# A Mamba-style scan: who forms the low half of the turned delta*x

## Chip, core and metric

The kernel runs on one core of a Trainium2 chip. The metric is device time in microseconds: one launch from start to end, as the median of several runs. In the text PE is TensorE, DVE is VectorE, ACT is ScalarE, POOL is GpSimd and SP is the engine that issues most DMAs.

## What is computed

The reference is a two-layer decoder: attention, quantized experts and a sparse gated network in layer 0; a selective scan (Mamba), a context attention and a mixture of experts in layer 1. The change lies in the selective scan:

```python
A = -jnp.exp(A_log)                                   # (512, 16)
delta = jax.nn.softplus(x @ W_d1.T @ W_d2.T + b_d2)   # (4, 256, 512)
Bt = x @ W_Bm.T
Ct = x @ W_Cm.T
def step(h, inp):
    x_t, d_t, b_t, c_t = inp
    h = jnp.exp(d_t[:, :, None] * A) * h + (d_t * x_t)[:, :, None] * b_t[:, None, :]
    y = jnp.einsum('ben,bn->be', h, c_t)
    return (h, y)
_, ys = jax.lax.scan(step, h0, xs)
```

There are 4 batches, 256 steps of time, 512 channels (4 blocks of 128) and 16 states a channel.

## The kernel before

The scan walks over 16 *slots*, one for each batch b and channel block e; the code calls a slot's number `p` or `slot`. Each slot has four *units*, q = 0 to 3, of four states each, 64 units in all, numbered k. For a unit

- ACT makes the decays exp(delta*A) of the four states (`decays`, tile `m_decay`, three buffers);
- PE makes the inputs delta*x*B of the four states with eight matmuls into a PSUM bank (`inputs`, tile `m_u`, two buffers, L1908). The stationary operand is delta*x turned so that time lies on the partitions (tile `m_dxT`); the moving one is a diagonal arrangement of B (`m_b_diag`);
- DVE runs four scans over 256 steps (`scans`, L1871, tile `m_h`, six buffers);
- POOL multiplies the four results with C (L1839), in place;
- PE sums over the states with identity matmuls on 64x64 tiles of the array (`sums`, L1933), four units later.

Once a slot PE also adds x*D (`skip`, L1919, at q = 0), joins the two halves of the sums (`whole`, L1941, at q = 1), and in slots 5, 6, 9, 10, 13 and 14 multiplies with half of the output weights (`out_product`, L1948, at q = 3). DVE then gates the sums (L1855) and adds the output product to the residual (L1861).

The turned delta*x is needed in two fp32r halves that together hold an f32: `high`, rounded, and the rest. It is prepared three slots ahead (`AHEAD`), by methods of the class `Keep`:

1. `product` (POOL, L1700): delta*x of a slot, into a part of the buffer that the traces call `XN`.
2. `repeat` (ACT, L1707): the same, each half twice.
3. `turn` (PE, L1717, at q = 2): four 128x128 transposes against the identity into the PSUM bank `TP` (`m_dxT_ps`).
4. `high` (ACT, L1724): copies the bank into the fp32r tile `m_dxT[..., 0, :]`.
5. `low` (DVE, L1728, after the scans of q = 3): bank minus `high`, into `m_dxT[..., 1, :]`.

The next `turn` waits until `low` has read the bank (semaphore `low_r`). Slots 0 to 2 are prepared in the stage before (`scan_inputs`) in bank `m_d_ps`, slots 3 to 15 in the scan, so there are thirteen of each step in it. Every engine's order is written out by hand, as a loop over k in the function `scan`; an engine waits in order, on semaphores.

Of the kernel before, what the change touches and what calls it, by code (L numbers as in the profile page):

```python
# [20 lines left out]
F32R = mybir.dt.float32r  # L21
ALU = mybir.AluOpType
ACT = mybir.ActivationFunctionType
AX = mybir.AxisListType

P = 128
# [9 lines left out]
KE = EI // P  # L36
# [10 lines left out]
NBLK = S // TB  # L47
# [14 lines left out]
class Count:  # L62
# [4 lines left out]
    def __init__(self, sem, per, lanes=1):  # L67
        self.sem, self.steps, self.per = sem, per, per * lanes
# [1591 lines left out]
class Keep:  # L1660


    def __init__(self, ctx, nc, nm, w, diag):
        self.nm, self.diag = nm, diag
        sb, _ = buffers(ctx, nc)
        self.x2, self.gate = sb("m_x2T", [P, KE, T]), sb("m_gateT", [P, KE, T])
        self.delta = sb("m_deltaT", [P, KE, T])
        self.A = sb("m_A", [P, KE * NS])
        self.skip = sb("m_skip_diag", [P, KE, P])
        n = NS // NQ  # L1670
        rows = sb("m_C", [P, 2, 2, n, S])
        third = w["m_wide"][0][:, :, :, :].rearrange("p a k e -> p (a k e)").rearrange("p (q n t) -> p q n t", q=2, n=n)
        self.C = [rows[:, 0, :, :, :], rows[:, 1, :, :, :], third]
        self.bT = sb("m_bT", [P, B, NQ, NBLK, n])
        self.ST = sb("m_dxT", [P, KE, NBLK, 2, P], F32R)
        room = nm.XN[:, :, :, :].rearrange("p b h f -> p (b h f)")
        self.dx = room[:, 0:2 * S].rearrange("p (r t) -> p r t", r=2)
        self.twice = room[:, 2 * S:6 * S].rearrange("p (r k g t) -> p r k g t", r=2, k=NBLK, g=2)
        self.dx_r, self.twice_r, self.high_r, self.low_r, self.tp_r = (
            nc.alloc_semaphore(f"m_{n}") for n in ("dx_r", "dx_twice", "dxT_high", "dxT_low", "dxT_ps_r"))  # L1680
        self.c_in = [nc.alloc_semaphore(f"m_c_in{i}") for i in range(3)]
        self.M = sb("m_b_diag", [P, 2, NQ, NBLK, TB * n], F32R)
        self.m_in = [[nc.alloc_semaphore(f"m_diag_in{i}_{q}") for q in range(NQ)] for i in range(2)]
        self.bc = sb("m_bcT", [2 * NS, T])
        self.bc_out = nc.alloc_semaphore("m_bc_out")
        self.c_dram = nc.dram_tensor("c_scratch", (NS, T), F32, kind="Internal").ap()
# [24 lines left out]
    def turn(self, eng, p, TP):  # L1711

        eng.wait_ge(self.twice_r, p + 1)
        if p:
            eng.wait_ge(self.low_r, p)
        for k in range(NBLK):
            mm = eng.transpose(TP[:, k * P:(k + 1) * P], self.twice[:, p % 2, k, :, :].rearrange("p g t -> p (g t)"),  # L1717
                               self.nm.ident[:, :])
        mm.then_inc(self.tp_r, 1)

    def high(self, eng, p, TP):

        eng.wait_ge(self.tp_r, p + 1)
        eng.activation(self.ST[:, p % KE, :, 0, :], TP[:, :].rearrange("p (k e) -> p k e", k=NBLK), ACT.Copy).then_inc(self.high_r, 1)  # L1724

    def low(self, eng, p, TP):
        eng.wait_ge(self.high_r, p + 1)
# [12 lines left out]
def scan(nc, nm, w, dram, keep):  # L1740
# [8 lines left out]
    with ExitStack() as ctx:  # L1749
        sb, ps = buffers(ctx, nc)  # L1750
        NN = NS // NQ
        UNITS, SLOTS, PAIRS = B * KE * NQ, B * KE, B * KE * NQ // 2
        NB, ND, LAG, AHEAD = 6, 3, 4, 3
# [5 lines left out]
        U = [ps(f"m_u{n}", 2) for n in range(2)]  # L1759
        YA, YB, TP = [ps(f"m_y{n}") for n in range(2)], ps("m_y_crossed"), ps("m_dxT_ps")  # L1760
        y_crossed = sb("m_y_crossed_sb", [P, 2, S])
        swap = sb("m_swap", [P, P])
        Y, O = ([bank[:, n * S:(n + 1) * S] for bank in YA] for n in range(2))
        LAST_O = [U[0][:, n * 2 * S:n * 2 * S + S] for n in range(TT)]
        sem = lambda n: nm.sems.new(n)
# [2 lines left out]
        part_r, whole_r, swapped = (sem(f"m_{n}") for n in ("y_part_r", "y_whole_r", "y_swap_r"))  # L1768
# [20 lines left out]
        @block.scalar  # L1789
        def _(eng):  # L1790
            def high(p):

                if p >= KE:
                    eng.wait_ge(u_r, NQ * (p - KE) + NQ)
                keep.high(eng, p, TP)

            def decays(k):
                b, e, q = at(k)
                if k >= ND:
                    eng.wait_ge(h_r, k - ND + 1)  # L1800
                for n in range(NN):
                    s = e * NS + q * NN + n
                    a = eng.activation(dec[:, k % ND, n, :], keep.delta[:, e, b * S:(b + 1) * S], ACT.Exp, scale=keep.A[:, s:s + 1])  # L1803
                a.then_inc(dec_r, 1)

            def parts(slot):

                eng.wait_ge(y_r, NQ * slot + NQ)
                if slot >= 2:
                    eng.wait_ge(whole_r, slot - 1)  # L1810
                eng.activation(y_crossed[:, slot % 2, :], YB[:, 0:S], ACT.Copy).then_inc(part_r, 1)  # L1811

            decays(0)
            for n in range(2):
                op = eng.activation(swap[:, n * P // 2:(n + 1) * P // 2], nm.ident[:, (1 - n) * P // 2:(2 - n) * P // 2], ACT.Copy)
            op.then_inc(swapped, 1)
            for k in range(1, 3):
                decays(k)
            for k in range(3, UNITS):
                slot, q = (k - 3) // NQ, (k - 3) % NQ  # L1820
                if q == 0 and slot + AHEAD < SLOTS:
                    keep.repeat(eng, slot + AHEAD)
                if q == 2 and slot + AHEAD < SLOTS:
                    high(slot + AHEAD)
                decays(k)
                if k % NQ == 1 and k // NQ >= 2:
                    parts(k // NQ - 2)
            parts(SLOTS - 2)
            parts(SLOTS - 1)
# [18 lines left out]
        @block.vector  # L1848
        def _(eng):
            def gated(slot):  # L1850
                b, e = slot // KE, slot % KE
                eng.wait_ge(whole_r, slot + 1)
                if e == 0 and b >= 2:
                    eng.wait_ge(o_r, TT * (b - 1))
                eng.tensor_tensor(yT[:, b % 2, e, :], Y[slot % 2], keep.gate[:, e, b * S:(b + 1) * S],  # L1855
                                  ALU.mult).then_inc(yT_r, 1)

            def add(b, h):
                eng.wait_ge(o_r, TT * b + h + 1)
                o = O[(KE - 1 + h) % 2] if b < B - 1 else LAST_O[h]  # L1860
                eng.tensor_tensor(nm.X[:, b, h, :], nm.X[:, b, h, :], o, ALU.add).then_inc(x_r, 1)  # L1861

            def scans(k):
                b, e, q = at(k)
                eng.wait_ge(dec_r, k + 1)
                eng.wait_ge(u_r, k + 1)
                if k >= NB:
                    eng.wait_ge(y_r, k - NB + 1)
                inputs = U[k % 2][:, :].rearrange("p (t n) -> p n t", n=NN)
                for n in range(NN):  # L1870
                    h = eng.tensor_tensor_scan(hb[:, k % NB, n, :], dec[:, k % ND, n, :], inputs[:, n, :], 0.0, ALU.mult, ALU.add)  # L1871
                h.then_inc(h_r, 1)

            for k in range(UNITS):
                slot, q = k // NQ, k % NQ
                scans(k)
                if q == 3 and slot + AHEAD < SLOTS:
                    keep.low(eng, slot + AHEAD, TP)
                if q == 1 and slot >= 2:
                    gated(slot - 2)  # L1880
                if q == 3 and slot > KE and slot % KE in (1, 2):
                    add(slot // KE - 1, slot % KE - 1)
            gated(SLOTS - 2)
            gated(SLOTS - 1)
            for b in range(B - 1):
                eng.wait_ge(x_r, TT * (b + 1))
                nm.statistics(eng, 4, b)
            for h in range(TT):
                add(B - 1, h)
            eng.wait_ge(x_r, TT * B)  # L1890
            nm.statistics(eng, 4, B - 1)

        @block.tensor
        def _(eng):
# [58 lines left out]
            for k in range(UNITS + LAG + 2):  # L1953
                slot, q = k // NQ, k % NQ
                if k < UNITS:
                    inputs(k)
                if LAG <= k < UNITS + LAG:
                    if (k - LAG) % NQ == 0:
                        skip((k - LAG) // NQ)
                    sums(k - LAG)  # L1960
                if q == 1 and slot >= 2:
                    whole(slot - 2)
                if q == 2 and slot + AHEAD < SLOTS:
                    keep.turn(eng, slot + AHEAD, TP)
                if q == 3 and KE < slot < SLOTS and slot % KE in (1, 2):
                    h = slot % KE - 1
                    out_product(slot // KE - 1, h, O[slot % 2])
# [546 lines left out]
```

## Time and profile before

| what | value |
|---|---|
| median of 3 runs | 840.87 us (840.38 to 841.74) |
| the profiled execution | 839.56 us, its span 837.8 us |
| busy in the span: PE, PE weight loads | 730.3 us (87%), 584.6 us (70%) |
| busy in the span: DVE, ACT, POOL | 533.3 (64%), 418.2 (50%), 339.1 us (40%) |
| the 256 scans (L1871) | 152.3 us busy, mean of one 665 ns |
| the 64 multiplies with C (L1839) | 113.4 + 37.8 us busy, mean of one some 2.38 us |
| mean granted clock of PE | 0.937 |

A busy share is over the whole span, in which stages with different limits follow one another. The scan begins at about 370 us and its last scans end at about 543 us. A row of the timeline gives the start, how long the instructions of that row took from the first one's start to the last one's end, the engine, the line, the operation, output and inputs by the program's names, and how many instructions lie in it. Instructions of one engine overlap at their ends, so what one costs is the time from its start to the start of the next.

### The profile page before, as it was taken

The page shows a single profiled execution, that of the slowest core. Times are in us where ns is not written, and L with a number is a line of the kernel's source. Part 1 is how long each engine was busy: PE and PEld are TensorE (multiplying, and loading weights), DVE is VectorE, ACT ScalarE, POOL GpSimd, SP SyncE. Part 2 cuts the span into 40 slices and gives each one's busy share as a digit, 9 for nine tenths or more (in the row PEclk, how much of TensorE's full clock was granted, in tenths as well). Part 3 has the DMA queues.
Part 4 walks back from the last instruction along what each step waited for, and adds up shares of the span by engine and source line. Part 5 has one row for each costly group of instructions (what it writes and reads, how often), then busy time and mean ns, then how long its engine had stood idle before and what let it go on. Part 6 is the DMA issues. An engine that isn't in the chain of part 4 may idle for free. (4 is left out here: it accounts for less than half of the span.)

```text
span 837.8 us, 14687 instructions
## 1 busy us (share of the span) xinstructions
PE 730.3 (87%) x5232; PEld 584.6 (70%) x5232; DVE 533.3 (64%) x1061; ACT 418.2 (50%) x865; POOL 339.1 (40%) x238
## 2 busy tenths in 40 slices
PE   5889998554999679729999999987899999999997
PEld 4667776353888655226777777756788888888886
DVE  5755554756677687549999999856534444444443
ACT  3534454674354155668777777443433333333331
POOL 2610030311044412109998989821133333333432
PEclk9989999676899879958999999999799999999999
DMA  9940000000000000566261701001133434334311
GB/s 330 346 167 2 1 2 2 0 2 0 1 1 1 1 1 1 107 114 141 43 160 35 169 23 31 1 1 58 57 102 108 111 103 116 108 111 110 109 44 51
DMA packets 32132, 60.09 MB, mean 72 GB/s; under 512 B 11147, under 2 KB 20619, under 8 KB 30924
## 3 DMA queue, kind: packets, MB, share of 16 engines
q1 hardware_dynamic: 32076, 59.35, 25.5%
q8 instruction: 34, 0.56, 0.3%
q14 instruction: 22, 0.18, 0.1%
HBM read 57.96 MB, written 9.78 MB: 81 GB/s over the span
## 5 line engine op out<-in xcount | busy, mean ns | idle before, releaser
L1871 DVE TENSOR_TENSOR_SCAN m_h<-m_decay,m_u 128x256 f32<-128x256 f32 x256 | 152.3, 665 | 13.3 <-ACT m_decay L1803 8.0
L1803 ACT ACTIVATE m_decay<-m_deltaT,m_A 128x256 f32<-128x256 f32 x256 | 109.1, 497 | 39.4 <-DVE m_h L1871 39.3
L2193 POOL TENSOR_TENSOR e_act<-e_gated,e_share_rows 128x512 f32<-128x512 f32 x48 | 78.8, 1643 | 121.8 <-DVE e_gated L2362 121.8
L1839 POOL TENSOR_TENSOR m_h<-m_h,m_C 128x1024 f32<-128x1024 f32 x48 | 113.4, 2384 | 34.2 <-DVE m_h L1871 34.2
L2362 DVE TENSOR_TENSOR e_gated<-e_silu,e_up 128x512 f32<-128x512 f32 x56 | 38.5, 688 | 108.4 <-ACT e_silu L2327 81.4
L1908 PE MATMUL m_u<-m_b_diag,m_dxT 128*128 128x256 f32 x512 | 82.2, 306 | 5.9 <-PEq L1264 4.0
L2327 ACT ACTIVATE e_silu<-e_gate 128x512 f32<-128x512 f32 x56 | 33.6, 600 | 101.8 <-PE e_gate L280 101.8
L1908 PEld LDWEIGHTS m_u<-m_b_diag,m_dxT 128*128 128x128 f32 x512 | 69.4, 198 | 18.4 <-issue 13.5
L1933 PE MATMUL m_y<-m_h,identity 64*64 64x256 f32 x512 | 69.6, 392 | 0.3 <-ACT m_y_crossed_sb L1811 0.2
L1933 PE MATMUL m_y_crossed<-m_h,identity 64*64 64x256 f32 x512 | 69.6, 392 | 0.0
L280 PE MATMUL e_out<-e_weights_high,e_act_high 128*128 128x256 f32 x224 | 63.5, 283 | 0.8 <-DVE e_act_low L2398 0.8
L280 PE MATMUL e_out<-e_weights_high,e_act_low 128*128 128x256 f32 x224 | 63.5, 283 | 0.0
L280 PE MATMUL e_out<-e_weights_low,e_act_high 128*128 128x256 f32 x224 | 63.5, 283 | 0.0
L670 DVE TENSOR_REDUCE a_neg_max<-a_scores 128x2 f32<-128x512 f32 x64 | 41.2, 686 | 25.5 <-PE a_scores L497 25.5
L2284 ACT ACTIVATE e_weights_high<-e_weights 128x768 fp32r<-128x768 f32 x28 | 23.7, 846 | 56.9 <-PE e_out L280 43.2
L280 PE MATMUL e_gate<-e_x_high,e_weights_high 128*128 128x512 f32 x112 | 45.1, 403 | 2.9 <-DVE e_weights_low L2354 2.9
L2354 DVE TENSOR_TENSOR e_weights_low<-e_weights,e_weights_high 128x768 fp32r<-128x768 f32 x28 | 27.2, 972 | 31.2 <-ACT e_weights_high L2284 31.2
L1122 POOL TENSOR_TENSOR s_kept_low<-s_kept,s_kept_high 128x512 fp32r<-128x512 f32 x16 | 25.2, 1606 | 50.4 <-ACT s_kept_high L1177 50.4
L1933 PEld LDWEIGHTS m_y<-m_h,identity 64*64 64x64 f32 x512 | 30.7, 133 | 21.2 <-issue 4.3
L280 PEld LDWEIGHTS e_out<-e_weights_high,e_act_high 128*128 128x128 f32 x224 | 43.0, 192 | 3.4 <-DVE e_act_low L2398 1.3
L280 PE MATMUL e_gate<-e_x_low,e_weights_high 128*128 128x512 f32 x112 | 44.7, 399 | 0.0
L280 PE MATMUL e_up<-e_x_high,e_weights_high 128*128 128x512 f32 x112 | 44.5, 398 | 0.0
(371 smaller groups left out, 1908.0 us busy)
## 6 DMA issues: line engine op xcount, KB each, us to landing
e_weights<-in_experts SPq DMA_DIRECT2D x28, 384.0 KB, 4.2
diag_scratch<-in_zeros SPq DMA_DIRECT2D x8, 1025.0 KB, 24.2
m_b_diag<-diag_scratch SPq DMA_DIRECT2D x32, 256.0 KB, 10.4
m_C<-c_scratch SPq DMA_DIRECT2D x6, 1024.0 KB, 9.6
e_share_rows<-share_scratch SPq DMA_DIRECT2D x16, 384.0 KB, 3.8
e_share_rows<-share_scratch SPq DMA_DIRECT2D x16, 256.0 KB, 3.9
m_wide<-c_scratch SPq DMA_DIRECT2D x2, 1024.0 KB, 11.9
e_share_rows<-share_scratch SPq DMA_DIRECT2D x16, 128.0 KB, 3.3
```

The source lines that it names most:

```text
L280: mm = eng.matmul(out, a, b, start=(start and s == 0), stop=(stop and s == len(parts) - 1), skip_group_check=True)
L670: op = eng.tensor_reduce(nmax[:, step % 2, :, 32 * (2 * pair + a)], SC[:, a * 512:(a + 1) * 512].rearrange("p (h t) -> p h t", h=TT), AX.X ...
L1122: eng.tensor_tensor(HL[:, q % 2, j, :], HS[:, j, :], HH[:, q % 2, j, :].bitcast(F32), ALU.subtract).then_inc(hl_r, 1)
L1803: a = eng.activation(dec[:, k % ND, n, :], keep.delta[:, e, b * S:(b + 1) * S], ACT.Exp, scale=keep.A[:, s:s + 1])
L1839: eng.tensor_tensor(hb[:, k % NB, :, :], hb[:, k % NB, :, :], keep.C[m % 3][:, q % 2, :, :], ALU.mult).then_inc(p_r, 1)
L1871: h = eng.tensor_tensor_scan(hb[:, k % NB, n, :], dec[:, k % ND, n, :], inputs[:, n, :], 0.0, ALU.mult, ALU.add)
L1908: mm = eng.matmul(U[k % 2][:, t * TB * NN:(t + 1) * TB * NN], ST[:, e, t, a, :], M[:, b % 2, q, t, :], start=(a == 0), stop=(a == 1))
L1933: mm = eng.matmul(bank[out, 0:S], nm.ident[rows, rows], hb[rows, k % NB, n, :], start=(q == 0 and n == 1), stop=(q == NQ - 1 and n == NN - ...
L2193: eng.tensor_tensor(AC[:, h, :], GU[:, h, :], rows, ALU.mult).then_inc(ac_r.sem, 1)
L2327: eng.activation(SG[:, u % 2, :], GP[u % 2][:, :], ACT.Silu).then_inc(si.sem, 1)
L2354: eng.tensor_tensor(WL[:, r % RING, :], W[:, r % RING, :], WH[:, r % RING, :].bitcast(F32), ALU.subtract)\
L2362: eng.tensor_tensor(GU[:, u % 2, :], SG[:, u % 2, :], UP[u % 2][:, :], ALU.mult).then_inc(gu_r.sem, 1)
```

## The change

- `turn` calls four plain matmuls with the turned operand as the stationary one and the identity as the moving one, where it called four transposes; together they are one accumulation group of the bank.
- A new tile `m_minus_identity` (fp32r) is made by ACT at the start of the scan.
- New `rest` (PE, L1731 in the changed code): one matmul of 512 columns adds minus-identity times `high` into the same bank, at q = 0 of the next slot. It waits for `high`.
- New `rest_out` (ACT, L1737): copies the bank into `m_dxT[..., 1, :]` and raises `low_r`. It stands between `high` of that slot and the next `repeat`, ahead of the decays of one more unit, and waits for `rest`.
- The thirteen `low` on DVE in the scan go. The three of the stage before stay.

```diff
+        self.rest_r = nc.alloc_semaphore("m_dxT_rest")
...
         for k in range(NBLK):
-            mm = eng.transpose(TP[:, k * P:(k + 1) * P], self.twice[:, p % 2, k, :, :].rearrange("p g t -> p (g t)"),
-                               self.nm.ident[:, :])
+            turned = self.twice[:, p % 2, k, :, :].rearrange("p g t -> p (g t)")
+            mm = eng.matmul(TP[:, k * P:(k + 1) * P], turned, self.nm.ident[:, :], start=(k == 0), stop=(k == NBLK - 1),
+                            skip_group_check=True)
         mm.then_inc(self.tp_r, 1)
...
+    def rest(self, eng, p, TP, minus):
+
+        eng.wait_ge(self.high_r, p + 1)
+        eng.matmul(TP[:, :], minus[:, :], self.ST[:, p % KE, :, 0, :], start=False, stop=True,
+                   skip_group_check=True).then_inc(self.rest_r, 1)
+
+    def rest_out(self, eng, p, TP):
+
+        eng.wait_ge(self.rest_r, p - 2)
+        eng.activation(self.ST[:, p % KE, :, 1, :], TP[:, :].rearrange("p (k e) -> p k e", k=NBLK), ACT.Copy).then_inc(self.low_r, 1)
...
-            op.then_inc(swapped, 1)
+            eng.activation(minus[:, :], nm.ident[:, :], ACT.Copy, scale=-1.0).then_inc(swapped, 1)
...
+                if q == 3 and slot + AHEAD < SLOTS:
+                    keep.rest_out(eng, slot + AHEAD, TP)
                 decays(k)
...
                 scans(k)
-                if q == 3 and slot + AHEAD < SLOTS:
-                    keep.low(eng, slot + AHEAD, TP)
...
+                if q == 0 and 0 < slot <= SLOTS - AHEAD:
+                    if slot == 1:
+                        eng.wait_ge(swapped, 1)
+                    keep.rest(eng, slot - 1 + AHEAD, TP, minus)
```

PE at q = 0 of a slot, before: `skip` (L1919), the sums of a unit (L1933) and the inputs of the next unit (L1908).

```order
L1919 MATMUL m_y0<-m_x2T,m_skip_diag 128x256
L1933 MATMUL m_y0<-m_h,identity 64x256 x2
L1933 MATMUL m_y_crossed<-m_h,identity 64x256 x2
L1933 MATMUL m_y0<-m_h,identity 64x256 x2
L1933 MATMUL m_y_crossed<-m_h,identity 64x256 x2
L1908 MATMUL m_u1<-m_b_diag,m_dxT 128x256 x8
```

The same place after; the lines have moved by 13.

```order
L1932 MATMUL m_y0<-m_x2T,m_skip_diag 128x256
L1946 MATMUL m_y0<-m_h,identity 64x256 x2
L1946 MATMUL m_y_crossed<-m_h,identity 64x256 x2
L1946 MATMUL m_y0<-m_h,identity 64x256 x2
L1946 MATMUL m_y_crossed<-m_h,identity 64x256 x2
L1731 MATMUL m_dxT_ps<-m_dxT,m_minus_identity 128x512
L1921 MATMUL m_u1<-m_b_diag,m_dxT 128x256 x8
```

The matmul L1731 now stands between the sums and the inputs.

ACT from the start of the scan through the first slot's preparation, before: decays (L1803), the swapped identity (L1815), `repeat` (L1707) and `high` (L1724).

```order
L1803 ACTIVATE m_decay<-m_deltaT,m_A 128x256 x4
L1815 ACTIVATE m_swap<-identity 128x64 x2
L1803 ACTIVATE m_decay<-m_deltaT,m_A 128x256 x8
L1707 ACTIVATE XN<-XN 128x512
L1803 ACTIVATE m_decay<-m_deltaT,m_A 128x256 x8
L1724 ACTIVATE m_dxT<-m_dxT_ps 128x4x128
L1803 ACTIVATE m_decay<-m_deltaT,m_A 128x256 x8
L1707 ACTIVATE XN<-XN 128x512
```

The same stretch after.

```order
L1816 ACTIVATE m_decay<-m_deltaT,m_A 128x256 x4
L1828 ACTIVATE m_swap<-identity 128x64 x2
L1829 ACTIVATE m_minus_identity<-identity 128x128
L1816 ACTIVATE m_decay<-m_deltaT,m_A 128x256 x8
L1708 ACTIVATE XN<-XN 128x512
L1816 ACTIVATE m_decay<-m_deltaT,m_A 128x256 x8
L1726 ACTIVATE m_dxT<-m_dxT_ps 128x4x128
L1816 ACTIVATE m_decay<-m_deltaT,m_A 128x256 x4
L1737 ACTIVATE m_dxT<-m_dxT_ps 128x4x128
L1816 ACTIVATE m_decay<-m_deltaT,m_A 128x256 x4
L1708 ACTIVATE XN<-XN 128x512
```

The negated identity (L1829) comes in ahead of the second group of decays, and the copy of the rest (L1737) parts the decays between `high` and `repeat`.

## Rows read from the trace of the kernel before

**Rows 1.** Busy time by stretch: PE, PEld, DVE, ACT, POOL, clock, DMA, GB/s.

```profile
402.00:413.00 11.00, 11.00 (x117) 8.18 (x114) 11.00 (x21) 8.93 (x23) 11.00 (x7) 1.00 0.02 7
```

**Rows 2.** Timeline of DVE, the first scans of slots 2 and 3.

```profile
394.10 4.72 DVE L1871 TENSOR_TENSOR_SCAN m_h<-m_decay,m_u 128x256 f32<-128x256 f32 x8
...
404.27 4.72 DVE L1871 TENSOR_TENSOR_SCAN m_h<-m_decay,m_u 128x256 f32<-128x256 f32 x8
```

**Rows 3.** Timeline of POOL, from a slot's first multiply to the next one's.

```profile
402.04 9.46 POOL L1839 TENSOR_TENSOR m_h<-m_h,m_C 128x1024 f32<-128x1024 f32 x4
...
412.14 4.73 POOL L1839 TENSOR_TENSOR m_h<-m_h,m_C 128x1024 f32<-128x1024 f32 x2
```

**Rows 4.** Timeline of PE: inputs of slot 2, then of slot 3's units, its turn.

```profile
392.04 1.22 PE L1908 MATMUL m_u<-m_b_diag,m_dxT 128*128 128x256 f32 x8
...
401.98 1.22 PE L1908 MATMUL m_u<-m_b_diag,m_dxT 128*128 128x256 f32 x8
...
404.59 1.21 PE L1908 MATMUL m_u<-m_b_diag,m_dxT 128*128 128x256 f32 x8
...
409.36 0.66 PE L1717 MATMUL m_dxT_ps<-identity,XN 128*128 128x128 f32 x4
409.77 1.19 PE L1908 MATMUL m_u<-m_b_diag,m_dxT 128*128 128x256 f32 x8
...
411.92 1.22 PE L1908 MATMUL m_u<-m_b_diag,m_dxT 128*128 128x256 f32 x8
```

**Rows 5.** Timeline of PE: an output product, inputs of slot 13, inputs of unit 61.

```profile
444.31 1.99 PE L1948 MATMUL m_y<-m_out,xnT 128*128 128x256 f32 x8
445.95 1.30 PE L1908 MATMUL m_u<-m_b_diag,m_dxT 128*128 128x256 f32 x8
...
509.49 1.22 PE L1908 MATMUL m_u<-m_b_diag,m_dxT 128*128 128x256 f32 x8
...
534.81 1.21 PE L1908 MATMUL m_u<-m_b_diag,m_dxT 128*128 128x256 f32 x8
```

**Rows 6.** The tile m_dxT_ps: instructions, durations in ns (least, median, most), first and last start.

```profile
L1717 PE MATMUL m_dxT_ps<-identity,XN x52: 272/273/332, 377.5 to 507.3; 128*128 128x128 f32 x52
L1724 ACT ACTIVATE m_dxT<-m_dxT_ps x13: 573/575/602, 380.6 to 508.0; 128x512 fp32r<-128x512 f32 x13
L1728 DVE TENSOR_TENSOR m_dxT<-m_dxT_ps,m_dxT x13: 664/667/668, 382.8 to 511.2; 128x512 fp32r<-128x512 f32 x13
```

**Rows 7.** Groups of PE over the span: busy us, mean ns, idle before.

```profile
L1908 PE MATMUL m_u<-m_b_diag,m_dxT 128*128 128x256 f32 x512 | 82.2, 306 | 5.9 <-PEq L1264 4.0 <-DVE m_h L1871 1.8
...
L1919 PE MATMUL m_y<-m_x2T,m_skip_diag 128*128 128x256 f32 x32 | 10.3, 405 | 0.3 <-DVE X L1861 0.2
```

**Rows 8.** Timeline of PE in the expert stage: plain f32 128x128, fp32r 128x512.

```profile
593.41 1.95 PE L2216 MATMUL e_out<-identity,e_share 128*128 128x128 f32 x16
595.12 0.49 PE L280 MATMUL e_gate<-e_x_high,e_weights_high 128*128 128x512 f32 x1
...
595.68 0.40 PE L280 MATMUL e_gate<-e_x_high,e_weights_low 128*128 128x512 f32 x1
595.91 0.40 PE L280 MATMUL e_gate<-e_x_high,e_weights_high 128*128 128x512 f32 x1
```

**Rows 9.** Timeline of PE: the first turn of the scan and what follows.

```profile
377.52 0.67 PE L1717 MATMUL m_dxT_ps<-identity,XN 128*128 128x128 f32 x4 [0.34 <-ACT XN L1707]
378.28 2.07 PE L1908 MATMUL m_u<-m_b_diag,m_dxT 128*128 128x256 f32 x8
```

**Rows 10.** Timeline of ACT: the decays of one unit.

```profile
409.03 1.71 ACT L1803 ACTIVATE m_decay<-m_deltaT,m_A 128x256 f32<-128x256 f32 x4 [0.60 <-DVE m_h L1871]
```

**Rows 11.** Timeline before the scan: the third turn, its copy, 128x128 copies on ACT.

```profile
354.64 0.63 PE L1717 MATMUL m_d_ps<-identity,XN 128*128 128x128 f32 x4 [0.89 <-DVE m_dxT L1728]
...
357.92 0.58 ACT L1724 ACTIVATE m_dxT<-m_d_ps 128x512 fp32r<-128x512 f32 x1
358.40 1.26 ACT L1534 ACTIVATE m_skip_diag<-identity,m_small 128x128 f32<-128x128 f32 x4
```

More of the change, by code:

```diff
@@ L1761, in scan @@
         y_crossed = sb("m_y_crossed_sb", [P, 2, S])
-        swap = sb("m_swap", [P, P])
+        swap, minus = sb("m_swap", [P, P]), sb("m_minus_identity", [P, P], F32R)
         Y, O = ([bank[:, n * S:(n + 1) * S] for bank in YA] for n in range(2))
```

## The prediction

> **What bounds the kernel now.** I read busy times by stretch first, then one slot of each engine in the timeline, then what single groups cost. The change sits in the scan, from about 370 to 545 us. In eleven microseconds of its middle PE (TensorE), DVE (VectorE) and POOL are busy for the whole of them, ACT (ScalarE) for 8.93 of 11.00, and the granted clock is 1.00, which is the 2.4 GHz level [rows 1]. Three engines are level, so what decides is each one's own time for a slot (one row block: four units of four scans each).
>
> A plain slot, from start to start: DVE needs 394.10 to 404.27 = 10.17 us [rows 2]; POOL, four multiplies and a product, 402.04 to 412.14 = 10.10 [rows 3]; PE 401.98 to 411.92 = 9.94, of which the unit with `skip` takes 2.61 and the bare unit 2.15 [rows 4]. DVE sets the plain slot, by 0.07 over POOL and 0.23 over PE. Six slots hold an output product on PE as well, 444.31 to 445.95 = 1.64 us [rows 5]; with 11.58 us there PE is the longest, as DVE gets only one addition more.
>
> How little PE waits is the number to keep. From the inputs of slot 2 at 392.04 [rows 4] to those of slot 13 at 509.49 [rows 5] are 117.45 us, and four of these eleven slots hold an output product; PE's own work is 11 x 9.94 + 4 x 1.64 = 115.90. It waits 1.55 us, 0.14 a slot. From 509.49 to the inputs of unit 61 at 534.81 [rows 5] are 25.32 us against 24.95 of own work (two slots without `turn` but with a product, 9.94 - 0.41 + 1.64 each, and a unit of 2.61): 0.37 of waits. Together 1.92 us.
>
> **The change, part by part.** *VectorE loses 13 `low`* of at most 0.67 us each, 8.7 us [rows 6]. Its plain slot falls to 9.5. That is worth nothing if PE's slot grows past 10.17, and POOL's 10.10 stands in the way in any case.
>
> *The turn becomes plain matmuls.* The diff swaps a transpose for a matmul of the same operands; on the engine these are different things. Thirteen turns of four transposes leave 52 matmul records, one each [rows 6], while the 16 plain f32 matmuls of `skip` leave 32, two each [rows 7]. So a turn goes from four pairs of weight load and matmul to eight. Before it takes 409.36 to 409.77 = 0.41 us [rows 4]. For after, the trace holds the shape itself: the eight plain 128x128 f32 matmuls against the identity of L2216, 16 records from 593.41 to the next group at 595.12, 0.107 us each [rows 8]. Eight make 0.855, that is +0.445 a turn. Bounds: +0 (one record each after all), and +0.78, if each pair goes at the pace of the scan's own inputs, eight in 1.19 us [rows 4]. I take 0.445, whose row has both shape and type. The first of the 13 turns, early in the stage, takes 377.52 to 378.28 = 0.76 [rows 9]; twice its records add 0.76. Sum: 12 x 0.445 + 0.76 = 6.1 us.
>
> The Trainium skill, page "TensorE: Matmul & The Clock Gate", section Terms, has the transpose mode as four times faster for FP32; by that a plain turn would cost 4 x 0.41 = 1.64 us and the sum would rise by 10. The rows above show twice the records at nearly the same pace, a factor of two; the factor of four is a rival below.
>
> *The rest is formed on PE*: 13 matmuls of 512 columns, fp32r on both sides, so one record each, as with the inputs (64 units of 8 matmuls, 512 records [rows 7]). Such a record steps by 0.23 us in the expert stage, 595.68 to 595.91 [rows 8]. The gap between the 64-row tiles of the sums and whatever follows them is there before too, so it isn't paid twice. Bounds: 0, and the 0.46 of the two records of `skip` (2.61 - 2.15 [rows 4]). I take 0.23, the row of its size and type: 13 x 0.23 = 3.0 us.
>
> Both stand on PE in line, ahead of the inputs that DVE's next scans need. Only PE's waits can hide them.
>
> *ScalarE copies the rest out*: 13 copies like `high`, 0.58 us [rows 6], 7.5 us in all, on an engine with 2 us free in eleven. The copy waits for `rest`; behind it in ACT's queue stand the decays of a unit and then `repeat`. By the order, `rest` ends after the inputs, the skip and the sums of one unit: 1.19 + 0.46 + 0.96 + 0.23 = 2.8 us after the scans that free the unit's bank. The copy and the decays, 1.71 us [rows 10], end at 5.1; the scans that need these decays come three units later, and a unit of DVE takes over 2.3 (10.17 with its other work is 2.5), so at 7.0. Some 1.8 us are spare, and a late PE delays those scans as well. I take 0; without this cover each copy costs its 0.58. The next `turn` now waits for this copy, where it waited for `low`; the copy is two PE units, over 4 us, ahead of it.
>
> *Singles at nothing.* The negated identity is one 128x128 copy of 1.26 / 4 = 0.31 us [rows 11], once, at the start of ACT's decays; at worst it shifts the first scans by that. The three turns of the stage before double too, +0.4 each; the last of them starts at 354.64, and its copy on ACT stands behind other work until 357.92 [rows 11], so over 2 us cover it. The change issues no DMA and moves none; POOL and SP keep their order.
>
> **The sum.** PE gains 6.1 + 3.0 = 9.1 us. Its plain slot becomes 9.94 + 0.445 + 0.23 = 10.6, above DVE's 9.5 and POOL's 10.1, so PE sets every slot and its 1.92 us of waits go: 9.1 - 1.9 = +7.2. The last slots hold a product and are PE's already, so the end moves by the same. The profiled execution took 839.56 us, 1.3 under the median 840.87: 846.8 for the one, 848.1 for the median.
>
> **The rivals.** *The other side:* if the new records slip into gaps of PE's pipeline, PE isn't later, and DVE's relief takes PE's waits away, at most 1.92 us: 838.9. It decides below an extra of 1.92 / 13 = 0.15 us a slot, against 0.675 worked out. For it: busy PE time is modelled. Against: the starts of units show `turn`, `skip` and the product at their full price. 3%.
> *The plain matmul costs what the transpose did*, since one operand is only the identity: 13 x 0.23 - 1.92 = +1.1, 842.0, which is no difference. Against it stands L2216, where an operand is the identity as well. 6%.
> *ACT becomes the wait*, the copy behind `rest` making the decays late: 7.5 on top, 855.6. For it: ACT's order is fixed. Against: the 1.8 us spare. 7%.
> *The factor of four*: 13 x 1.23 + 3.0 - 1.9 = +17.1, 858.0. It is the rule of the skill's page named above; the records speak against it. 3%.
>
> **How the numbers follow.** The forecast, PE-bound with doubled turns, has 81%. Its own bounds: the turn at +0.78 gives 852.1, `rest` at 0.46 gives 851.1; the turn at about half its extra gives 845. A range of 844.5 to 852.0 leaves out the rivals and no more than 2 in 10. About 0.2%, 1.7 us, is what a measurement of this kernel can tell from no change: slower 0.92, the same 0.06, faster 0.02.
>
> **What would show it.** In the changed profile: 104 records of the turn in the scan, 0.107 us each; 13 of `rest`, with 0.23 us to the next start; plain slots of 10.6 us; DVE idle about 1 us a slot, released by `m_u`; POOL idle about 0.5. I am wrong on the turn if it leaves 52 records, wrong on ACT if DVE's waits name `m_decay`, and wrong altogether if the plain slot stays at 10.17.

## The result: four to seven microseconds slower

| | before | after |
|---|---|---|
| median of 8 runs, us | 840.87 (837.36 to 841.74) | 845.15 (843.01 to 850.67) |
| ratio, 95% interval | 1 | 1.0065 (1.004 to 1.0089) |
| profiled execution, us | 839.56 | 849.07 |
| its span, us | 837.8 | 846.1 |
| plain slot on PE, from inputs to inputs, us | 9.94 | 10.67 |

By the ratio that is +5.5 us (3.4 to 7.5); the two medians differ by 4.3. A second measurement on another chip, `e4_after_again` below, gave 1.0083 (1.0054 to 1.0111), +7.0 us, with medians 7.3 apart. The forecast was +7.2 us, 848.1. The two medians of the changed kernel lie 3 us apart, so the parts of the sum are read from the traces, further down.

Timeline of PE in the changed kernel: the first turn of the scan, then slot 3, with start, duration, line, tile and count; the sums on 64x64 tiles stand where lines are left out. It answers [rows 4] and [rows 9].

```profile
378.34 1.70 PE L1719 MATMUL m_dxT_ps<-identity,XN 128*128 128x128 f32 x8 [0.53 <-ACT XN L1708]
379.70 1.63 PE L1921 MATMUL m_u<-m_b_diag,m_dxT 128*128 128x256 f32 x6
...
399.58 1.16 PE L1719 MATMUL m_dxT_ps<-identity,XN 128*128 128x128 f32 x8
400.50 1.19 PE L1921 MATMUL m_u<-m_b_diag,m_dxT 128*128 128x256 f32 x8
...
402.64 1.22 PE L1921 MATMUL m_u<-m_b_diag,m_dxT 128*128 128x256 f32 x8
...
405.26 0.50 PE L1731 MATMUL m_dxT_ps<-m_dxT,m_minus_identity 128*128 128x512 f32 x1
405.59 1.11 PE L1921 MATMUL m_u<-m_b_diag,m_dxT 128*128 128x256 f32 x8
...
408.00 1.30 PE L1921 MATMUL m_u<-m_b_diag,m_dxT 128*128 128x256 f32 x8
...
413.31 1.22 PE L1921 MATMUL m_u<-m_b_diag,m_dxT 128*128 128x256 f32 x8
```

The slot takes 402.64 to 413.31 = 10.67 us, where it took 9.94. A turn takes 399.58 to 400.50 = 0.92 us instead of 0.41. The rest stands 405.26 to 405.59 = 0.33 ahead of the next inputs, and the unit behind it is 0.11 shorter than before: 405.59 to 408.00 = 2.41, where in the kernel before the same unit took 404.59 to 407.11 = 2.52. So the rest adds some 0.22 to 0.23, and turn and rest together make the 0.73 us by which the slot is longer.

The tile of the turned delta*x in the changed kernel, as in [rows 6]:

```profile
L1719 PE MATMUL m_dxT_ps<-identity,XN x104: 275/275/422, 378.3 to 514.0; 128*128 128x128 f32 x104
L1726 ACT ACTIVATE m_dxT<-m_dxT_ps x13: 569/576/583, 381.4 to 514.5; 128x512 fp32r<-128x512 f32 x13
L1731 PE MATMUL m_dxT_ps<-m_dxT,m_minus_identity x13: 496/496/504, 384.3 to 518.8; 128*128 128x512 f32 x13
L1737 ACT ACTIVATE m_dxT<-m_dxT_ps x13: 597/598/599, 384.9 to 519.3; 128x512 fp32r<-128x512 f32 x13
```

The turn's records are doubled, 52 to 104; the rest is one record each.

Timeline of DVE in the changed kernel, one slot, as in [rows 2]; in brackets stands the idle time ahead of a group:

```profile
401.78 4.73 DVE L1886 TENSOR_TENSOR_SCAN m_h<-m_decay,m_u 128x256 f32<-128x256 f32 x8 [0.60 <-issue]
406.79 2.42 DVE L1886 TENSOR_TENSOR_SCAN m_h<-m_decay,m_u 128x256 f32<-128x256 f32 x4 [0.28 <-issue]
409.13 0.40 DVE L1870 TENSOR_TENSOR xnT<-m_y,m_gateT 128x256 f32<-128x256 f32 x1
409.44 2.41 DVE L1886 TENSOR_TENSOR_SCAN m_h<-m_decay,m_u 128x256 f32<-128x256 f32 x4
412.45 4.73 DVE L1886 TENSOR_TENSOR_SCAN m_h<-m_decay,m_u 128x256 f32<-128x256 f32 x8 [0.60 <-issue]
```

VectorE, freed of `low`, now waits 0.60 + 0.28 us in a slot of 10.67, behind the turn and behind the rest. What was taken from it has become idle time.

The waits of the changed kernel from 380 to 520 us (who waited for whom: us in total, times, longest):

```profile
ACT m_dxT L1737 <- PE m_dxT_ps L1731: 36.7, 13, 4.1
POOL m_h L1854 <- DVE m_h L1886: 12.5, 24, 1.5
DVE m_h L1886 <- issue: 10.1, 22, 0.6
...
DVE m_h L1886 <- PE m_u L1921: 3.0, 5, 0.7
```

DVE waits 13.1 us in all, POOL 12.5 and ACT, at its new copy, 36.7. None of them sets the slot, for PE does not wait: in the middle of the scan (row below) it is busy for all of 123.48 us. The name `issue` says only that the profile shows no releaser; both times DVE starts 1.2 to 1.3 us after PE's inputs (400.50 to 401.78, 405.59 to 406.79), much as it does where the profile names `m_u` (436.29 to 437.68 = 1.39).

**Where the profiled execution's own +8.3 us of span lies.** The first inputs of the scan start 0.6 us later (370.65 to 371.27). From there to the first work of the next stage, `c_bank` (553.5 before, 560.3 after), the scan takes 189.0 us instead of 182.9: +6.1. From there to the first `e_act_high` of the expert stage (600.8 and 609.1) it is 48.84 instead of 47.26: +1.6. Behind that, 237.0 in both. The +1.6 is in a stage that the change does not touch, and a second profile of the kernel before shows most of it as well, 48.6 (`e8_before_again`), while `e7_copy_twice`, which holds the whole change, takes 45.5 there.

### The profile page after: what moved, and what is told of

The parts are those of the page before. It is cut to its first block and busy times, and to the rows that moved or that the text cites. A ratio compares the mean times of both kernels' runs of the same rounds, so it can differ in the third digit from the quotient of the medians.

```text
span 846.1 us, 14843 instructions
## 1 busy us (share of the span) xinstructions
PE 739.0 (87%) x5309; PEld 595.9 (70%) x5309; DVE 527.6 (62%) x1048; ACT 419.6 (50%) x879; POOL 339.4 (40%) x238
## 5 line engine op out<-in xcount | busy, mean ns | idle before, releaser
L1816 ACT ACTIVATE m_decay<-m_deltaT,m_A 128x256 f32<-128x256 f32 x256 | 107.0, 496 | 7.2 <-DVE m_h L1886 7.2
L1921 PE MATMUL m_u<-m_b_diag,m_dxT 128*128 128x256 f32 x512 | 79.9, 301 | 5.6 <-PEq L1264 4.0
L280 PE MATMUL e_gate<-e_x_high,e_weights_low 128*128 128x512 f32 x112 | 44.5, 397 | 0.0
```

Of the source, the lines that this page charges most:

```text
L280: mm = eng.matmul(out, a, b, start=(start and s == 0), stop=(stop and s == len(parts) - 1), skip_group_check=True)
L1921: mm = eng.matmul(U[k % 2][:, t * TB * NN:(t + 1) * TB * NN], ST[:, e, t, a, :], M[:, b % 2, q, t, :], start=(a == 0), stop=(a == 1))
```

## The experiments

The theory is a sum on PE: each turn adds 0.5 us and each rest 0.23 to an engine that hardly waits, less what DVE's relief gives back, a good microsecond in the stretch used below. Its rivals are that the copy on ACT makes the decays late, that the plain matmul is not what costs, and that VectorE's relief is worth something by itself. To tell them apart closely I use the scan's middle, from the start of the skip product of slot 4 to that of slot 15: the clock is full there in every kernel, and the first slots, where it is not, are left out. Eight turns and nine rests lie in it (by the counts of matmuls, below). The line below each experiment is that stretch: its bounds, length, and busy us (and instructions) of PE, PEld (PE's weight loads), DVE, ACT and POOL, then granted clock, DMA share and GB/s. First the kernel before:

```profile
423.11:541.75 118.64, 118.14 (x1174) 85.30 (x1172) 113.72 (x202) 83.60 (x197) 108.30 (x52) 1.00 0.27 66
```

and the changed one:

```profile
425.04:548.52 123.48, 123.48 (x1216) 90.80 (x1214) 109.34 (x192) 83.87 (x203) 107.28 (x52) 1.00 0.23 59
```

The first four ran on one chip, the second four on another. The kernel before had a median of 840.90 us beside the first and 840.66 beside the second.

### e1_transposed_rest: the rest on PE, the turn left a transpose

Against the changed kernel:

```diff
             mm = eng.matmul(TP[:, k * P:(k + 1) * P], turned, self.nm.ident[:, :], start=(k == 0), stop=(k == NBLK - 1),
-                            skip_group_check=True)
+                            is_transpose=True, skip_group_check=True)
```

> The changed kernel with one thing put back: the four matmuls of the turn are transposes again, in one accumulation group, and the rest is still added on PE and copied out by ACT. Theory A (PE's time for a slot sets the scan): PE's plain slot is 9.94 + 0.22 to 0.23 for the rest = 10.17, which is where DVE stood before, so the scan gains 13 x 0.23 less PE's 1.9 us of waits: +1.1 us against before, 5 to 6 us below the changed kernel; 52 records of the turn, 0.41 us each turn. Theory B (the new order on ACT, a copy that waits for PE, is what costs): this kernel keeps that order and is as slow as the changed one, +5 us or so.

Measured: 840.96 us, ratio 1.0007 (0.9983 to 1.0032). Timeline of PE, one slot with its turn and its rest:

```profile
401.11 1.22 PE L1921 MATMUL m_u<-m_b_diag,m_dxT 128*128 128x256 f32 x8
...
403.73 0.50 PE L1731 MATMUL m_dxT_ps<-m_dxT,m_minus_identity 128*128 128x512 f32 x1
404.06 1.11 PE L1921 MATMUL m_u<-m_b_diag,m_dxT 128*128 128x256 f32 x8
...
408.72 0.66 PE L1719 MATMUL m_dxT_ps<-identity,XN 128*128 128x128 f32 x4
409.13 1.19 PE L1921 MATMUL m_u<-m_b_diag,m_dxT 128*128 128x256 f32 x8
...
411.28 1.22 PE L1921 MATMUL m_u<-m_b_diag,m_dxT 128*128 128x256 f32 x8
```

and its middle stretch:

```profile
422.51:541.99 119.48, 119.48 (x1184) 86.80 (x1182) 109.35 (x192) 84.12 (x204) 108.20 (x52) 1.00 0.29 65
```

The turn is back to four records and 0.41 us, and the slot takes 10.17, the old 9.94 and 0.23. By the medians the time is that of the kernel before. In the middle stretch it is 119.48 - 118.64 = 0.84 us longer: what the rest costs PE and what DVE is spared nearly cancel. So the rest on PE, with the copy and the wait on ACT that go with it, makes 0.84 of the 4.84 us that the changed kernel loses in this stretch.

### e2_plain_turn_low: the turn as plain matmuls, the rest still on VectorE

Against the kernel before:

```diff
-            mm = eng.transpose(TP[:, k * P:(k + 1) * P], self.twice[:, p % 2, k, :, :].rearrange("p g t -> p (g t)"),
-                               self.nm.ident[:, :])
+            turned = self.twice[:, p % 2, k, :, :].rearrange("p g t -> p (g t)")
+            mm = eng.matmul(TP[:, k * P:(k + 1) * P], turned, self.nm.ident[:, :], start=(k == 0), stop=(k == NBLK - 1),
+                            skip_group_check=True)
```

> The kernel before with one thing changed: the turn's transposes are plain matmuls in one group; low stays on VectorE, no rest on PE, no new copy on ACT. Theory A: PE's plain slot becomes 9.94 + 0.51 (a turn takes 0.92 us in the changed kernel, 0.41 before) = 10.45, above DVE's 10.17: 12 x 0.51 + 0.85 less 1.9 us of waits = +5.0 us against before. Theory B: nothing on ACT has moved, so no change, within 1 us.

Measured: 845.45 us, ratio 1.0053 (1.0033 to 1.0073). Its middle stretch:

```profile
426.06:547.50 121.44, 121.44 (x1207) 89.12 (x1205) 113.65 (x201) 82.93 (x194) 107.74 (x52) 1.00 0.26 63
```

One part of the change alone, with VectorE's work as it was, makes the kernel 4.5 us slower, 2.80 of it in this stretch. The stretch holds 32 matmuls more than that of `e3_copy_only` (1207 against 1175), four for each of eight turns.

### e3_copy_only: VectorE relieved and PE not burdened

As `e1_transposed_rest`, but without the matmul of the rest:

```diff
     def rest_out(self, eng, p, TP):
...
-        eng.wait_ge(self.rest_r, p - 2)
+        eng.wait_ge(self.high_r, p + 1)
...
-                if q == 0 and 0 < slot <= SLOTS - AHEAD:
-                    if slot == 1:
-                        eng.wait_ge(swapped, 1)
-                    keep.rest(eng, slot - 1 + AHEAD, TP, minus)
```

> The changed kernel with transposes in the turn and without the matmul that forms the rest: ACT copies the bank as it stands, so the second half of the turned delta*x holds all of it and not the rest of it. PE has exactly the work of before, VectorE has no low, ACT has the copy. It prices VectorE's relief alone. Theory A: PE (9.94 plain, 11.58 with a product) and POOL (10.10) are next, so only PE's waits of before can go: 0 to -1.9 us against before, plain slots of 10.0 to 10.1 us. Rival C (VectorE's time was the limit): 13 x 0.58 = -7.5 us. Theory B (ACT's order costs): slower than before.

Measured: 838.44 us, ratio 0.9978 (0.996 to 0.9996). Its middle stretch:

```profile
424.71:542.15 117.44, 117.44 (x1175) 85.14 (x1173) 109.34 (x192) 87.67 (x203) 109.07 (x53) 1.00 0.31 69
```

This kernel leaves the rest out, so it is no version to use; it prices VectorE's relief alone. That can be worth 1.2 us in the stretch, 2.5 us by the medians, 0.2%. It is also the floor to count from, for PE does not wait in this stretch, and a plain slot takes 9.94 (its inputs start at 403.77 and 413.71), its own work. Timeline of POOL in the same kernel:

```profile
404.84 9.40 POOL L1854 TENSOR_TENSOR m_h<-m_h,m_C 128x1024 f32<-128x1024 f32 x4
414.20 0.74 POOL L1701 TENSOR_TENSOR XN<-m_deltaT,m_x2T 128x256 f32<-128x256 f32 x1
414.91 4.70 POOL L1854 TENSOR_TENSOR m_h<-m_h,m_C 128x1024 f32<-128x1024 f32 x2
```

POOL needs 404.84 to 414.91 = 10.07 for this slot, and still PE's, which has no wait in the whole stretch (117.44 of 117.44 busy), is 9.94. A plain slot of POOL's may be longer than PE's, as the slots with an output product give it time to catch up: behind the first two of them, slots 5 and 6, it waits 1.07 us for DVE (ahead of 450.78).

### e4_after_again: the changed kernel beside these

> The changed kernel once more, on the same chip as the others, for the comparison and for a second profile. Theory A: +5 to +6 us against before; plain slots of 10.67 us again. The first profile lost 1.6 us at the start of the expert stage and 0.6 us ahead of the scan, neither of which the change touches; if these are chance, they are not there again.

Measured: 848.19 us, ratio 1.0083 (1.0054 to 1.0111); its middle stretch takes 123.48 us, as in the first profile. Counted from `e3_copy_only` on the same chip, the rest alone is +2.5 us (`e1_transposed_rest`), the turn alone +7.0, both +9.75: the two parts add up to within the noise of the medians. The second profile repeats the first: the scan takes 189.0 us again, and the later start (371.4) and the longer stage behind the scan (48.6) are there again too. Those two were expected to vanish if they are chance. What speaks for chance all the same is the kernel before, whose second profile starts its scan later still and takes as long in that stage (`e8_before_again`).

### e5_rest_and_nought: the rest's price doubled

Against the changed kernel, one matmul of a zero weight with the same columns ahead of each rest:

```diff
         eng.wait_ge(self.high_r, p + 1)
+        eng.matmul(TP[:, :], nought[:, :], self.ST[:, p % KE, :, 0, :], start=False, stop=False, skip_group_check=True)
         eng.matmul(TP[:, :], minus[:, :], self.ST[:, p % KE, :, 0, :], start=False, stop=True,
...
+            eng.activation(nought[:, :], nm.ident[:, :], ACT.Copy, scale=0.0)
```

> The changed kernel with one more 512-column fp32r matmul in front of each rest, whose stationary operand is all zeros, so it adds nothing to the bank; one more 128x128 copy on ACT at the start makes it. Theory A (PE sets every slot, nothing hides its work): 13 x 0.22 to 0.23 = +2.9 to +3.0 us in the scan against the changed kernel (first inputs to the end of the scan 189.0 us there, 192 here), plain slots of 10.89 us. Rival (PE has room again, because the changed kernel's time is in waits for ScalarE's copy): 0 to +1.

Measured: 848.49 us, ratio 1.0096 (1.0068 to 1.0124). Timeline of PE at the rest:

```profile
402.46 0.50 PE L1731 MATMUL m_dxT_ps<-m_dxT,m_nought 128*128 128x512 f32 x1
402.80 0.39 PE L1732 MATMUL m_dxT_ps<-m_dxT,m_minus_identity 128*128 128x512 f32 x1
403.03 1.11 PE L1924 MATMUL m_u<-m_b_diag,m_dxT 128*128 128x256 f32 x8
```

and the middle stretch:

```profile
422.71:548.29 125.58, 125.58 (x1224) 92.50 (x1222) 109.33 (x192) 83.86 (x203) 107.27 (x52) 1.00 0.25 58
```

A second matmul takes 402.80 to 403.03 = 0.23 us, and the stretch grows by 125.58 - 123.48 = 2.10 = 9 x 0.233. Nothing of it is hidden. The whole scan takes 192.1 us (367.9 to 560.0), 3.1 more than the changed kernel's 189.0, and 13 x 0.23 is 3.0. The medians alone could not have told this: the two ratios' intervals overlap.

### e6_low_twice: VectorE burdened instead

Against the kernel before, `low` twice, the first into a spare tile:

```diff
         eng.wait_ge(self.high_r, p + 1)
+        if spare is not None:
+            eng.tensor_tensor(spare[:, :, :], TP[:, :].rearrange("p (k e) -> p k e", k=NBLK),
+                              self.ST[:, p % KE, :, 0, :].bitcast(F32), ALU.subtract)
```

> The kernel before with the subtraction low done twice in each of the 13 slots, the first time into a spare tile. Theory A says that DVE set the plain slots before, by only 0.23 us over PE: 10.17 + 0.58 = 10.75 us in plain slots, while the slots with a product have 0.95 us of room (11.58 against 10.63). So +4 us (7 plain slots in the window) up to +7.5 us (all 13). Rival (PE set the scan before, so that DVE has room): 0 to +1.5.

Measured: 846.61 us, ratio 1.0072 (1.0053 to 1.009). Timeline of DVE, one slot:

```profile
406.08 4.72 DVE L1875 TENSOR_TENSOR_SCAN m_h<-m_decay,m_u 128x256 f32<-128x256 f32 x8
410.72 0.40 DVE L1859 TENSOR_TENSOR xnT<-m_y,m_gateT 128x256 f32<-128x256 f32 x1
411.03 4.72 DVE L1875 TENSOR_TENSOR_SCAN m_h<-m_decay,m_u 128x256 f32<-128x256 f32 x8
415.67 0.66 DVE L1729 TENSOR_TENSOR m_spare<-m_dxT_ps,m_dxT 128x512 fp32r<-128x512 f32 x1
416.25 0.68 DVE L1731 TENSOR_TENSOR m_dxT<-m_dxT_ps,m_dxT 128x512 fp32r<-128x512 f32 x1
416.85 4.72 DVE L1875 TENSOR_TENSOR_SCAN m_h<-m_decay,m_u 128x256 f32<-128x256 f32 x8
```

and the middle stretch:

```profile
425.33:549.49 124.16, 119.62 (x1175) 85.09 (x1173) 118.89 (x212) 83.68 (x197) 108.39 (x52) 1.00 0.26 62
```

In a plain slot DVE runs without a gap, 406.08 to 416.85 = 10.77 us, and over the stretch PE is busy for only 119.62 of 124.16 us. So VectorE and TensorE stood nearly level before: 0.60 us more a slot on the one (10.77 - 10.17) costs +5.5 us in this stretch, and 0.73 more on the other +4.8. That is also why 0.6 us a slot less on VectorE gives back so little: TensorE stood 0.23 behind it.

### e7_copy_twice: ScalarE's new copy made longer

Against the changed kernel, a copy of 384 columns into a spare tile ahead of the copy of the rest:

```diff
         eng.wait_ge(self.rest_r, p - 2)
+        eng.activation(spare[:, :, :], TP[:, P:].rearrange("p (k e) -> p k e", k=NBLK - 1), ACT.Copy)
         eng.activation(self.ST[:, p % KE, :, 1, :], TP[:, :].rearrange("p (k e) -> p k e", k=NBLK), ACT.Copy).then_inc(self.low_r, 1)
```

> The changed kernel with ScalarE's copy of the rest made longer: in front of it stands a copy of 384 of the 512 columns into a spare tile, some 0.45 us, after the same wait. Theory A: ACT has about 1.8 us spare behind the wait, so no change in the scan, within 0.3 us. Rival B (the copy and the decays queued behind it are on the path): 13 x 0.45 = +5.9 us.

Measured: 847.55 us, ratio 1.0077 (1.0047 to 1.0107). Its middle stretch:

```profile
426.51:549.99 123.48, 123.48 (x1216) 90.80 (x1214) 109.33 (x192) 87.27 (x213) 107.37 (x52) 1.00 0.26 60
```

The length is that of the changed kernel: ScalarE's copy is hidden, and one nearly twice as long still is. How much room is left shows in the timeline of ACT, first in the changed kernel:

```profile
405.79 0.60 ACT L1737 ACTIVATE m_dxT<-m_dxT_ps 128x512 fp32r<-128x512 f32 x1 [2.42 <-PE m_dxT_ps L1731]
406.28 1.69 ACT L1816 ACTIVATE m_decay<-m_deltaT,m_A 128x256 f32<-128x256 f32 x4
```

then in this one:

```profile
407.26 0.49 ACT L1737 ACTIVATE m_spare<-m_dxT_ps 128x384 fp32r<-128x384 f32 x1 [2.04 <-PE m_dxT_ps L1731]
407.65 0.59 ACT L1738 ACTIVATE m_dxT<-m_dxT_ps 128x512 fp32r<-128x512 f32 x1
408.12 1.70 ACT L1818 ACTIVATE m_decay<-m_deltaT,m_A 128x256 f32<-128x256 f32 x4
...
410.24 3.30 ACT L1818 ACTIVATE m_decay<-m_deltaT,m_A 128x256 f32<-128x256 f32 x8
```

The decays right behind the copy are those of unit q = 2. In the changed kernel they end at 406.28 + 1.69 = 407.97, and the scans of that unit start at 409.44 (DVE's timeline above): 1.47 us spare. Here they end at 409.82 and the scans, by the timeline of DVE, start at 410.91, which leaves 1.09:

```profile
410.91 2.41 DVE L1888 TENSOR_TENSOR_SCAN m_h<-m_decay,m_u 128x256 f32<-128x256 f32 x4
413.92 4.73 DVE L1888 TENSOR_TENSOR_SCAN m_h<-m_decay,m_u 128x256 f32<-128x256 f32 x8 [0.60 <-ACT m_decay L1818]
```

The second line looks as if ScalarE had become the wait after all. It had not: the decays of that unit, q = 3, are the first four of the eight from 410.24, over by about 411.9, two microseconds ahead of 413.92. And the wait is 0.60 as before, 413.92 - 406.73 = 7.19 us after the start of the rest (406.73 here), as in the changed kernel, 412.45 - 405.26 = 7.19. The name of a releaser is inferred; the length and the place of a wait decide.

### e8_before_again: the kernel before, a second profile

> The kernel before, profiled once more, to see which differences between profiles are chance. Expected: scan of 182.9 us from the first inputs to the end, as in the first profile. Open: whether the granted clock at the start of the expert stage stays at 1.2 GHz for 9 us in all, as in its first profile, or for 17, as in both profiles of the changed kernel; and whether the low stretch at the start of the scan is 6 us, as in its first profile, or 3.5, as in the changed kernel.

Measured: 840.83 us, ratio 0.9997 (0.9982 to 1.0013). Its middle stretch takes 118.63 us against 118.64, so this stretch repeats to 0.01 us. Outside it the profiles differ: the scan as a whole takes 181.9 us (373.15 to 555.1) instead of 182.9, and the stage behind it 48.6 instead of 47.3. Of the two open points, the clock at the start of the expert stage went as in the changed kernel (0.80 in the last section's stretch), and at the start of the scan it hardly fell at all (0.98 from 377 to 387 us).

### The sum

| kernel | stretch, us | over e3_copy_only | made of |
|---|---|---|---|
| e3_copy_only | 117.44 | 0 | PE's own work |
| before, e8_before_again | 118.64, 118.63 | 1.20 | waits of PE behind DVE |
| e1_transposed_rest | 119.48 | 2.04 | 9 rests, 0.227 each |
| e2_plain_turn_low | 121.44 | 4.00 | 8 turns, 0.50 each |
| after, e7_copy_twice | 123.48 | 6.04 | both: 2.04 + 4.00 |
| e5_rest_and_nought | 125.58 | 8.14 | both, and 9 x 0.233 |
| e6_low_twice | 124.16 | 6.72 | waits of PE behind DVE |

The two parts add without a remainder, and the waits of before go once. Each term was run alone.

## Why the prediction was right, step by step

**What bounds the kernel.** The prediction had DVE setting the plain slot before, at 10.17, with PE at 9.94 behind it. That is half of it. PE's own starts go 392.04, 401.98, 411.92 [rows 4], slots of 9.94: as I read it, DVE fell behind in plain slots and caught up in those with an output product, where PE is longer by 1.64. PE was already the bound over several slots, and DVE cost it only its few waits. The count of these waits, 1.92 us, was read from the same rows and is what the sum used, and it held, although it starts only at slot 2. `e3_copy_only` gives 1.20 us in the middle stretch and, for the whole scan (179.9 us), 2.0 against the second profile of the kernel before and 2.9 against the first. Whom PE waited for in the kernel before, the waits from 391 to 510 us name in part:

```profile
ACT m_decay L1803 <- DVE m_h L1871: 28.0, 44, 1.7
PEld m_y L1933 <- ACT m_y_crossed_sb L1811: 1.8, 4, 0.6
```

The longest named wait of PE's weight loads is for ACT's copy of the crossed sums, which stands in ACT's queue behind decays that wait for DVE; for DVE's `m_h` directly it is 0.8. So by these names DVE held PE up in part by way of ACT, which the prediction does not say.

POOL's 10.10 does not "stand in the way in any case", as the prediction put it: in `e3_copy_only` POOL takes 10.07 and the slot 9.94. For the forecast this changed nothing, since PE's new slot lies above both.

**The turn.** The mechanism was right, with 104 records for 52. The size was a little low: 0.115 us a record, not 0.107, so +0.51 a turn and not +0.445, some 0.8 us in twelve turns. The first turn adds 0.60 (378.34 to 379.70 = 1.36 instead of 0.76), not 0.76. By the Trainium skill, page "TensorE: Matmul & The Clock Gate", section Terms, with the transpose mode four times faster for FP32, a turn would have taken an estimated 4 x 0.41 = 1.64 us. The trace does not agree: 0.92 against 0.41, a factor of 2.2.

**The rest.** 0.23 us was foreseen; 0.23 was measured in three ways: from the starts in a slot (0.33 less the 0.11 by which the next unit is shorter), from the 2.04 us of nine rests in `e1_transposed_rest`, and from the second matmul of `e5_rest_and_nought`.

**PE's sum.** 6.1 + 3.0 = 9.1 was foreseen. The changed kernel's scan less that of `e3_copy_only`, 189.0 - 179.9, is 9.1. That it agrees so well is in part luck. The terms by their measured sizes, 12 x 0.51 + 0.60 + 13 x 0.23, make 9.7. Of the 0.6 between, 0.5 lies ahead of the middle stretch: 53.77 - 50.71 = 3.06 us there, for 3.56 by the terms. PE is idle there for 2.11 us in the changed kernel (busy 51.66 of 53.77) and for 2.47 in `e3_copy_only` (48.24 of 50.71), at a granted clock of 0.93 in both, so it looks as if part of the extra work went into waits; no run tests that. The turn, sized 0.6 too small in the sum, and this shortfall offset each other.

**The waits that vanish.** In the middle stretch PE is busy for all of 123.48 us. Less the waits of before, the profiled scans give +6.1 against the first profile of before (+1.3 ahead of the middle stretch, +4.84 in it, nothing behind) and +7.1 against the second (+2.2, +4.85, nothing); +7.2 was foreseen. The two profiles of before differ ahead of the middle stretch, where their granted clock is 0.90 and 0.96; as the program is the same, the change does not govern that.

**ScalarE's copy** cost nothing, as foreseen; its cover is 1.47 us where the prediction worked out "some 1.8". `e7_copy_twice` uses up 0.38 of it without a loss, so the rival of a late ScalarE falls.

**The singles** show no cost that can be told from the profile: the scan's first inputs start 0.6 us later than in the first profile of before, and 1.9 us earlier than in the second.

**The rivals.** VectorE's relief did not outweigh the records (`e3_copy_only` has it at 0.2%, for a kernel that does not pay for them). The plain matmul cost more than the transpose did (`e2_plain_turn_low`, +4.5 us by itself). ScalarE did not become the wait, and the factor of four did not appear.

**Telltales.** Foreseen: 104 records, 13 rests with 0.23 to the next start, plain slots of 10.6, DVE idle about 1 us a slot, POOL about 0.5. Found: 104, 13 with 0.33 to the next start (0.23 net), 10.67, 0.88, and some 0.5 of POOL in a plain slot (more in those with an output product; 12.5 us in 24 waits from 380 to 520 us). The releaser of DVE was foreseen as `m_u`; the profile names it in 5 waits of that stretch, and no releaser in 22.

No version here that forms the rest beats the kernel before. `e1_transposed_rest` does what the change set out to do, VectorE forming no part of the rest, at the time of before; the one kernel that is faster leaves the rest out, and by 0.2%.

## What to carry to other kernels

Before moving work off an engine, take its slot and the next engine's and look how far apart they are over several slots, not in one: here 8.7 us of VectorE's work was worth some 2 us, as TensorE was all but full. Price the whole edit on the engine that receives it, the operation that was only exchanged too: the exchanged transposes added twice what the new matmuls did. Where f32 transposes must share a bank with a later matmul, keep them transposes within one accumulation group, as in `e1_transposed_rest`: half the records, and 0.41 us instead of 0.92 a turn.

## What the runs showed of the hardware that was not expected

The stretches at the lower clock are not fixed by the kernel. From 570 to 620 us, around the start of the expert stage, the granted clock of the kernel before was, in its first profile:

```profile
570.00:620.00 50.00, 41.71 (x211) 35.97 (x210) 27.46 (x79) 19.06 (x38) 11.80 (x15) 0.86 0.23 72
```

and in its second:

```profile
570.00:620.00 50.00, 42.13 (x202) 36.76 (x201) 27.25 (x77) 17.95 (x36) 11.40 (x14) 0.80 0.22 65
```

With two levels, 0.5 (1.2 GHz) and 1 (2.4 GHz), that is 0.14 x 50 / 0.5 = 14 us at 1.2 GHz in one and 20 in the other. The changed kernel has 0.80 as well. Over all ten profiles the time from `c_bank` to `e_act_high` goes with this clock and not with the kernel: the four with 0.80 take 48.6 to 49.5 us, the six with 0.86 or 0.90 take 45.5 to 47.4, and two of these six (`e5_rest_and_nought`, `e7_copy_twice`) hold the whole change. In the first slots of the scan, 377 to 387 us, the clock is 0.66 in the first profile of before, 0.98 in the second and 0.83 in the changed kernel. The start of the scan moves as well: 370.65 and 373.15 us in the two profiles of before, 367.9 to 374.0 over all ten. A comparison of one profile each can therefore be off by 1 to 3 us outside the middle stretch, which agrees to 0.01 us.

Four f32 transposes can open one bank as a group, and an fp32r matmul adds to what they left: that form, in `e1_transposed_rest`, costs the same 0.41 and 0.23 us as the parts by themselves. And a matmul whose weights are all zero costs what the one with the negated identity does, 0.23 us for 512 columns (`e5_rest_and_nought`).
